# Two PSUM buffers in flight in the gate transposes and the expert-bias stage of an attention and mixture-of-experts layer

### What does this kernel compute?

```python
xn = _layernorm(x, axis=-1)                       # x: (8, 2048, 1024) f32
x = x + _L0_attn_ref(xn, ...) + _L0_ffn_ref(xn, ...)

# attention: 16 heads of 64, windows of 256 queries over 512 keys
qkv = (x @ w_qkv.T + b_qkv)
attn = softmax(dots * SCALE); out = attn @ v
return out @ w_proj.T + b_proj

# ffn: E=8 experts, TOP_K=2, D=1024, H=2048; all experts are computed
logits = xt @ gate_w.T + gate_b
top_v, top_i = jax.lax.top_k(logits, TOP_K)
h0 = einsum('td,ehd->eth', xt, w0) + b0
h1 = einsum('td,ehd->eth', xt, w1) + b1
act = h0 * silu(h1)
out_all = einsum('eth,edh->etd', act, w2) + b2
out = (softmax(top_v)[:, :, None] * selected(out_all, top_i)).sum(axis=1)
```

### What was edited?

In both loops TensorE waited, before each matmul, for the copy or add of the previous tile; now it waits for that of two tiles ago, the last user of the same PSUM bank. In the bias stage each VectorE add is now issued with `dr=True`, which puts a drain instruction of VectorE before it.

```diff
+    gwt_evacs = {}
     gwt_evac = 0
     for tt in range(NTT):
         bk = 6 + tt % 2
         rec.wait("tensor", cv, gw_done)
-        rec.wait("tensor", cv, gwt_evac)
+        if tt >= 2:
+            rec.wait("tensor", cv, gwt_evacs[tt - 2])
         tr_done = step("tensor", lambda t, bk=bk, tt=tt: t.matmul(
             pb[bk][0:8, 0:128], gw_sb[:, tt * 8:(tt + 1) * 8], id_f32[:],
             start=True, stop=True), ct)
         rec.wait("vector", ct, tr_done)
-        gwt_evac = step("vector", lambda v, bk=bk, tt=tt: v.tensor_copy(
+        gwt_evacs[tt] = step("vector", lambda v, bk=bk, tt=tt: v.tensor_copy(
             gwT_sb[:, tt * 128:(tt + 1) * 128], pb[bk][0:8, 0:128]), cv)
+    gwt_evac = gwt_evacs[NTT - 1]
...
+    b2_evacs = {}
     b2_evac = 0
+    j2 = 0
     for dt in range(NDT):
         for c in range(NTC):
-            bk = 6 + (dt * NTC + c) % 2
-            rec.wait("tensor", cv, max(gwTb_done, b2_evac, proj_evac[NDT - 1]))
+            bk = 6 + j2 % 2
+            rec.wait("tensor", cv, max(gwTb_done, proj_evac[NDT - 1]))
+            if j2 >= 2:
+                rec.wait("tensor", cv, b2_evacs[j2 - 2])
             rec.wait("tensor", dcg, consts_g)
             bdone = step("tensor", lambda t, dt=dt, c=c, bk=bk: t.matmul(
                 pb[bk][:], b2sb[:, dt * 128:(dt + 1) * 128],
                 gwTb_sb[:, c * 512:(c + 1) * 512], start=True, stop=True), ct)
             rec.wait("vector", ct, bdone)
             rec.wait("vector", cv, proj_evac.get(dt, 0))
-            b2_evac = step("vector", lambda v, dt=dt, c=c, bk=bk: v.tensor_tensor(
+            b2_evacs[j2] = step("vector", lambda v, dt=dt, c=c, bk=bk: v.tensor_tensor(
                 SUM[dt][:, c * 512:(c + 1) * 512], SUM[dt][:, c * 512:(c + 1) * 512],
-                pb[bk][:], ALU.add), cv)
+                pb[bk][:], ALU.add), cv, dr=True)
+            j2 += 1
+    b2_evac = b2_evacs[j2 - 1]
```

### What did one profiled run look like?

One profiled execution on the slowest core, in us unless ns is written; L12 is line 12 of the kernel. 1 busy time (PEld: TensorE's weight loads), 2 busy tenths in 40 slices (PEclk: granted clock), 3 DMA queues, 4 the chain that ended last, 5 costly groups with the idle time before them and its releaser, 6 DMA issues.

```text
span 3366.4 us, 38242 instructions; the slowest of 8 cores (3357.3 to 3366.5 us)
## 1 busy us (share of the span) xinstructions
PE 3103.8 (92%) x15274; PEld 1447.3 (43%) x15274; DVE 1049.5 (31%) x1812; ACT 512.9 (15%) x665; POOL 312.5 (9%) x311
## 2 busy tenths in 40 slices
PE   3679868599999999999999999999999999999993
PEld 0534444244444444444444444444444444444441
DVE  3423575322332233223322332233223322332233
ACT  2100490021002100210012001200120112011100
POOL 0410000111001100110011001100110011001001
PEclk7579898699999999999999999999999999999997
DMA  3233001633135414431443143314440543053105
GB/s 122 88 30 47 1 2 26 88 38 39 19 53 51 41 13 61 46 38 13 68 39 38 13 69 38 38 13 69 39 41 10 74 40 38 7 75 38 20 25 175
DMA packets 310573, 150.15 MB, mean 45 GB/s; under 512 B 285296, under 2 KB 287728, under 8 KB 306296
## 3 DMA queue, kind: packets, MB, share of 16 engines
q0 software_dynamic: 304016, 113.84, 30.1%
q10 hardware_dynamic: 2304, 16.78, 1.5%
q1 hardware_dynamic: 4080, 17.09, 1.4%
HBM read 252.53 MB, written 8.45 MB: 78 GB/s over the span
## 4 chain that ended last, share of the span: by engine, by line
PE 89%; DVE 4%; DMA 2%; ACT 2%; issue 2%; POOLq 1%; DVEq 0%; POOL 0%; ACTq 0%; SPq 0%
PE pd L783 26%; PE pb L825 26%; PE pd L789 26%; PE pd L512 3%; DMA xs<-xT 2%; PE pd L545 2%; ACT exp L623 1%; PE pd L708 1%; PE pb L512 1%; DVE SUM L731 1%; PE pd L409 1%; PE pd L608 1%; PE pb L726 1%; POOLq L232 0%; PE pb L708 0%
## 5 line engine op out<-in xcount | busy, mean ns | idle before, releaser
L783 PE MATMUL pd<-xn,w0sl 128*128 128x512 bf16 x4096 | 969.3, 379 | 1.6 <-DVEq L213 1.6
L789 PE MATMUL pd<-xn,w1sl 128*128 128x512 bf16 x4096 | 967.9, 379 | 0.0
L825 PE MATMUL pb<-act,W2T 128*128 128x512 bf16 x4096 | 885.3, 379 | 14.7 <-DVE act L804 14.7
L804 DVE SCALAR_TENSOR_TENSOR act<-pd,b0cols,sil 128x512 bf16<-128x512 f32 x512 | 384.4, 751 | 1388.7 <-ACT sil L798 1388.7
L798 ACT ACTIVATE sil<-pd,b1cols 128x512 bf16<-128x512 f32 x512 | 351.7, 687 | 2199.9 <-PE pd L789 2199.9
L825 PEld LDWEIGHTS pb<-act,W2T 128*128 128x128 bf16 x4096 | 400.2, 98 | 499.8 <-issue 18.4
L783 PEld LDWEIGHTS pd<-xn,w0sl 128*128 128x128 bf16 x4096 | 401.0, 98 | 486.0 <-issue 3.7
L789 PEld LDWEIGHTS pd<-xn,w1sl 128*128 128x128 bf16 x4096 | 400.9, 98 | 483.8 <-issue 0.8
L830 DVE TENSOR_TENSOR tmpb<-pb,gwb 128x512 f32<-128x512 f32 x256 | 177.1, 692 | 525.5 <-PE pb L825 525.5
L192 POOL DMA_DIRECT2D w0sl<-w0T x128 | 112.1, 876 | 1619.3 <-PE pd L789 1540.8
L832 DVE TENSOR_TENSOR SUM<-SUM,tmpb 128x512 bf16<-128x512 bf16 x256 | 180.5, 705 | 19.7 <-issue 0.9
(11 more groups left out here) (87 smaller groups left out, 717.1 us busy)
## 6 DMA issues: line engine op xcount, KB each, us to landing
w0sl<-w0T POOLq DMA_DIRECT2D x128, 256.0 KB, 4.5
w1sl<-w1T POOLq DMA_DIRECT2D x128, 256.0 KB, 5.4
W2T<-w2T POOLq DMA_DIRECT2D x8, 4096.0 KB, 30.5
xs<-xT SPq DMA_DIRECT2D x12, 1024.0 KB, 7.0
xs<-xT ACTq DMA_DIRECT2D x12, 1024.0 KB, 6.9
qksl<-wqkvT POOLq DMA_DIRECT2D x16, 256.0 KB, 4.7
gwb<-gw_scratch POOLq DMA_DIRECT2D x8, 512.0 KB, 31.9
outT<-ob ACTq DMA_DIRECT2D x4, 1024.0 KB, 5.0
```

The lines of the kernel that those rows point to most:

```text
L783: step("tensor", lambda t, s=slot, dt=dt, tc=tc, par=par: t.matmul(pb[par * 2][:], w0sl[s][:, dt * 128:(dt + 1) * 128], xn[dt][:, tc * 512 ...
L789: h_mm_done[(e, ht)] = step("tensor", lambda t, s=slot, dt=dt, tc=tc, par=par: t.matmul(pb[par * 2 + 1][:], w1sl[s][:, dt * 128:(dt + 1) * ...
L804: act_evac[(e, i)] = step("vector", lambda v, ht=ht, tc=tc, par=par, bcol=bcol: v.scalar_tensor_tensor(out=act[ht][:, tc * 512:(tc + 1) * ...
L825: b_last_mm = step("tensor", lambda t, ht=ht, dt=dt, tc=tc, bk=bk: t.matmul(pb[bk][:], W2T_sb[:, ht * D + dt * 128:ht * D + dt * 128 + 128 ...
```

### How long did it take before?

| what | before |
|---|---|
| time, median of 2 (range) | 3374.0 us (3373.45 to 3374.54) |
| profiled execution: time | 3368.3 us |
| its span, slowest core | 3366.5 us |
| spans of the 8 cores | 3357.3 to 3366.5 us |
| granted TensorE clock, mean | 0.949 to 0.953 |
| PE, DVE, ACT, POOL busy | 92%, 31%, 15%, 9% |
| PE busy, clock, 176 to 198 us (gate transposes) | 9.35 of 22 us, 0.50 |
| PE busy, clock, 600 to 620 us (bias stage) | 7.54 of 20 us, 0.50 |
| PE busy, clock, 660 to 680 us (experts) | 20 of 20 us, 1.00 |
| gate transposes, first matmul to end of last copy | 179.5 to 197.6 us |
| bias stage, first matmul to end of last add | 589.9 to 638.8 us |

### What happened to the run time?

Change in run time: -0.35%.

| what | before | after |
|---|---|---|
| time, median | 3372.0 us (9 runs) | 3359.9 us (10 runs, 3357.3 to 3363.7) |
| ratio of the runs, 95% interval | | 0.9965 (0.9955 to 0.9976) |
| profiled execution: time | 3368.3 us | 3361.7 us |
| its span, slowest core | 3366.5 us (core 3) | 3359.7 us (core 6) |
| spans of the 8 cores, mean | 3361.4 us | 3351.6 us |

One run of before (3666.8 us; the median of the other eight is 3371.8 us), and some in the experiments, had a die at a lower granted clock; ratios and comparisons leave those out.

What follows compares the result with a forecast made beforehand. VectorE and TensorE taking turns bound both stages, with GpSimd's drain holding the experts after the bias stage. From 3374.0 us, 8.5 us for the transposes and nothing for the bias stage gave 3365.5 us, 8 chances in 10 for 3352 to 3372 us.

Steps and rivals of the forecast that it cites:

- The bias stage gives nothing: Bias stage: 31 turns shrink by 23.9 us, but GpSimd's drain holds the experts' first matmul, so nothing was counted.
- the term 8.5 us: Gate transposes: 15 turns of 1.14 us halve to 0.57 us a tile, giving back 8.5 us that reach the end.
- VectorE as the new limit of the bias stage: Bias stage: 0.69 us an add plus a 0.08 us gap make 0.77 us a tile, where a turn took 1.54 us.
- Slower or not faster: Whole kernel: slower by over 2% had chance 0.01; not faster meant 3376.6 us, with no chance of its own.
- The rival: Transposes keep their pace at TensorE clock 0.50, 32 added drains cost 0.08 us each: 3376.6 us; no chance of its own.
- The other rival: Barrier before the experts: up to the whole 23.9 us of the bias stage come on top, 3341.6 us; no own chance.

### Why was the prediction right?

**Main cause.** The kernel got faster by 11.8 us (ratio 0.9965, 0.9955 to 0.9976) because the 16 gate transposes no longer alternate strictly with their copies: the way from the first copy to the first QKV matmul fell from 24.2 to 15.3 us in the mean of the cores. With the transposes changed alone, the ratio was the same 0.9965 (0.9952 to 0.9978). The trace shows 8.9 us of that gain; the rest is open, as said below. The bias stage, the larger of the two edits, was 22 us shorter and gave almost none of it, because the experts then waited 19.0 to 24.4 us for GpSimd, whose drain at the barrier ends only when its own loads have landed.

**The bias stage gives nothing: right in the main, off by about 2 us.** The prediction read GpSimd's 47 us drain on the chain of waits and set it beside the landing of `gwb`. With the bias stage changed alone, one run took 3370.3 us against 3374.4 us, and the mean span of a die's cores fell by 1.9 us. Two runs show that the drain is what held the rest: with the other engines not waiting for GpSimd at that barrier, the changed kernel took 3340.8 us, and with `W2T` and `gwb` issued after the barrier, 3341.5 us, where before took 3374.4 us. In the latter the drain fell from 45.3 to 14.4 us, so its length is that of the transfers. It ended 0.49 us after the landing of `gwb` on every core wherever `gwb` was issued ahead of the barrier, and 0.41 us after that of the last slice where it was not. Whether it waits for the landing itself or for something that ends together with it was not told apart.

The experts started 2.5 us sooner after the first bias add in the changed kernel (46.4 us, before 48.9). Before, GpSimd's drain ended 46.9 us after that add in the mean of the cores and VectorE's drain 48.2 us; on six of the eight cores VectorE came last. I had read one core, where the two all but coincided. Once VectorE is out of the way the experts start 0.36 us after GpSimd's drain; by my estimate that gives 48.9 - (46.9 + 0.36), so some 1.7 us. The other 0.8 us is a drain that happened to be shorter in that profile (45.3 us, before 46.1). With the bias stage changed alone it was longer (47.3 us), and the experts came only 0.6 us sooner.

**Two waits of the same length.** In the kernel before, both VectorE's turns and GpSimd's drain ended within a few microseconds of each other. Taking only GpSimd's wait away from the kernel before gave a ratio of 0.9997 (0.9985 to 1.0009); making only the adds quick moved the experts' start by 0.6 us; both together, on top of the transposes, gave some 22 us more than the transposes alone (3340.8 against 3362.4 us).

**The transposes: right in kind, the term 8.5 us a little small.** A turn, one matmul and its copy with the waits between them, took 1.14 us before. The prediction put a tile at half of it, 0.57 us, at the granted clock of 0.50, and had no row that showed the half. The copies spread over 7.8 us on the slowest core, 0.52 us a tile; in the mean of the cores the spread shrank by 9.2 us, and 8.9 us of it reached the first QKV matmul. Half a turn came out because TensorE became the limit: its four matmuls for two tiles (the trace shows two for each) take 1.01 of 1.12 us, as its pieces in the chain of waits show (start us, us; core 6):

```profile
182.96 1.01 PE pb L473 x4
183.97 0.10 issue
184.08 1.01 PE pb L473 x4
```

What I missed is the clock: it rose within the stage. Windows of the changed kernel's core 6 (start and end us, length, busy us of PE, PEld, DVE, ACT, POOL with counts, granted clock, DMA share, GB/s):

```profile
181.00:185.50 4.50, 4.08 (x18) 1.02 (x16) 2.23 (x8) 0.00 (x0) 0.00 (x0) 0.50 0.02 4
185.50:189.00 3.50, 2.40 (x16) 0.84 (x14) 1.88 (x7) 0.00 (x0) 0.00 (x0) 0.99 0.00 0
```

and VectorE's timeline there (start us, us from the first start to the last end of the copies in a row):

```profile
184.77 0.70 DVE L477 COPY gwT<-pb 8x128 f32<-8x128 f32 x2 [0.41 <-PE pb L473]
185.85 0.53 DVE L477 COPY gwT<-pb 8x128 f32<-8x128 f32 x2 [0.38 <-PE pb L473]
186.76 0.53 DVE L477 COPY gwT<-pb 8x128 f32<-8x128 f32 x2 [0.38 <-PE pb L473]
```

Two tiles took 1.12 us (182.96 to 184.08 in the chain) at the lower level (1.2 GHz) and 0.91 us (185.85 to 186.76) at the upper (2.4 GHz). Before the change the same core's transposes ran at 0.50 from end to end. By my estimate the rise is worth some 0.5 us: 15 tiles at 0.56 us would have spread over 8.4 us, and the mean of the cores is 7.9 us.

**Forecast and measured time.** The forecast lies 5.6 us above the measured 3359.9 us; 2.0 us of that is the start, 3374.0 us where nine runs gave 3372.0. Of the gain of 11.8 us the stages show 11.1 in the mean of the cores: 8.9 in the transposes and 2.5 at the experts' start, less 0.3 in the experts. The mean span of the cores fell by only 9.8 us from one profile to the other, since in the one after the stretches ahead of the transposes and between the two stages were 1.8 us longer, and the one behind the experts 0.5 us shorter. All these lie within the interval of 8.1 to 15.2 us. Why the transposes alone came out at 12.0 us (7.4 to 16.2), where their stage shows 8.9, stays open too.

**VectorE as the new limit of the bias stage: right.** 0.77 us an add was forecast. After, 25.3 us over 31 is 0.82 us, 0.78 us in the median, and TensorE is on time for all but two of the 32 adds. The chain of waits of the changed kernel whose other engines don't wait for GpSimd (core 1) shows that pace (start us, us):

```profile
608.16 0.62 DVE SUM L738
608.77 0.03 issue
608.80 0.09 DVEq L232
608.89 0.04 issue
608.94 0.69 DVE SUM L738
```

The line with DVEq L232 is the drain that the change put before each add. It stands on VectorE's path but costs the time nothing while the stage ends 20 us ahead of GpSimd. What the stage would take without it was not tried.

**Slower or not faster: didn't happen.** The rival had the transposes keep their pace under the lower clock, for 3376.6 us. They halved it before the clock rose: 1.12 us for two tiles at 0.50. The other rival had the whole bias stage come on top, for 3341.6 us, if the drain doesn't wait for the transfers or these finish sooner once VectorE is idle. Neither happened: `gwb` landed 41.5 us after its issue before, 40.7 us after, and 42.6 us with the bias stage changed alone, each in the mean of the cores. Its time is close to what the kernel takes once the wait for GpSimd is gone, 3340.8 us.

On the drain itself, the Trainium skill (Perfetto Trace Analysis, section Per-engine timelines) draws DRAIN as an instruction of the sequencer alone, whose reported time starts only after its semaphore wait. By that reading GpSimd's 46.19 us are all execution, and nothing in the section says that they contain transfers; here the measured lengths decide, 14.3 us with the slices alone and 46.19 us with `W2T` and `gwb` behind them. The same skill (DMA: Bandwidth & Descriptors, section Two DMAs through the same engine are not ordered) says that a DMA's completion semaphore is the ordering that a kernel has. This kernel waits on such semaphores before it uses each load, so for these loads the barrier needed nothing from GpSimd; leaving that wait out gave 20 us.

### What carries over to other kernels?

A barrier is as late as its latest engine: before speeding up a stage that ends in one, read the end of every engine's drain there, on all cores, and not only the chain. Where GpSimd has issued large loads just ahead of the barrier, issue them behind it, or leave GpSimd out of what the others wait for, if each load has its own semaphore. Alone this need not help, as a slow stage beside it can hold for just as long. Two PSUM banks are worth nothing if the matmul still waits for the copy before it rather than for the one two before.

### What did the runs show of the hardware that I had not expected?

- TensorE's granted clock went from 0.50 to 0.99 in the middle of a stage of small f32 matmuls. TensorE was busy for 4.08 of 4.5 us ahead of the rise; before the change, with the same matmuls busy for 5.22 of 10 us, it stayed at 0.50. The rise came on all eight cores, 2.5 to 5.4 us after the first copy. In the changed bias stage it stayed at 0.50 with 17.47 of 25 us busy.
- GpSimd's drain took 42 to 51 us at one barrier, with 4 MB and 0.5 MB loads in flight, and 13.0 to 15.8 us without them; it ended 0.49 and 0.41 us after the last landing, the same on every core. At the barrier ahead of attention, with no load of GpSimd's under way, its drain took 0.04 us; VectorE's took 0.71 us at the barrier ahead of the experts.
- In one profile of the changed kernel `gwb` landed 38.4 to 43.7 us after its issue, from core to core. While the drain was on the path, this spread went straight into the time at which each core's experts began: 44.1 to 49.4 us after the first bias add, and 26.6 to 26.7 us on every core once it was off.
